# Two attention blocks of a gated layer: where the softmax sums are divided out, and how projections and norms are laid over the chunks

**Profile.** How to read it: one execution, slowest core, us unless ns; L and a number is a source line. 1 busy time by engine, 2 the same in 40 slices (tenths; PEclk the granted TensorE clock), 3 DMA queues, 4 the chain that set the end, 5 groups by cost and what they waited for, 6 DMA issues and landing times. The chain is left out here.

```text
span 1989.8 us, 50304 instructions
## 1 busy us (share of the span) xinstructions
PE 1686.4 (85%) x16824; PEld 1271.5 (64%) x16824; DVE 1354.1 (68%) x3874; ACT 1243.5 (62%) x5495; POOL 925.7 (47%) x1003
## 2 busy tenths in 40 slices
PE   3699999999997896799999999996998059999970
PEld 2366666767666665366666666665776059999970
DVE  1488888888876676377877777776675525676651
ACT  0488888888886442477777777774454036666650
POOL 3434334343310466455555555533222377775526
PEclk9899999999999998699999999999999569999995
DMA  3000000004300000000000000003100023434322
GB/s 85 12 7 13 7 7 12 7 13 131 89 2 2 1 1 4 4 5 3 5 4 3 5 3 5 2 2 105 30 28 22 19 86 118 119 112 124 103 85 80
DMA packets 111277, 72.91 MB, mean 37 GB/s; under 512 B 18208, under 2 KB 104224, under 8 KB 111072
## 3 DMA queue, kind: packets, MB, share of 16 engines
q1 hardware_dynamic: 97552, 46.92, 8.3%
q0 software_dynamic: 9824, 21.78, 3.7%
q10 hardware_dynamic: 3696, 1.58, 0.3%
HBM read 36.68 MB, written 33.55 MB: 35 GB/s over the span
## 5 line engine op out<-in xcount | busy, mean ns | idle before, releaser
L557 ACT ACTIVATE a_e<-a_ps_s,a_nmax 128x128 f32<-128x128 f32 (+1 forms) x2048 | 680.2, 376 | 173.3 <-DVE a_nmax L675 172.9
L557 ACT ACTIVATION_READ_ACCUMULATOR a_e<-a_ps_s,a_nmax 128x1 f32 x2048 | 485.4, 237 | 0.0
L411 PEld LDWEIGHTS a_ps_t<-ident,a_e 128*128 128x128 f32 (+1 forms) x2048 | 237.8, 146 | 201.6 <-issue 81.0
L675 DVE TENSOR_REDUCE a_nmax<-a_ps_s 128x4 f32<-128x512 f32 (+1 forms) x512 | 278.5, 576 | 107.5 <-PE a_ps_s L398 107.5
L411 PE MATMUL a_ps_t<-ident,a_e 128*128 128x128 f32 (+1 forms) x2048 | 312.4, 281 | 28.5 <-POOL a_e L897 17.6
L897 POOL TENSOR_TENSOR a_e<-a_e,a_rden 128x308 f32<-128x308 f32 x256 | 179.3, 701 | 245.0 <-DVE a_rden L699 243.6
L1648 ACT ACTIVATE moe_h<-moe_ps_h,moe_w 128x128 f32<-128x128 f32 x640 | 183.1, 369 | 99.7 <-PE moe_ps_h L1602 98.6
L688 DVE COPY a_eT<-a_ps_t 77x512 f32<-77x512 f32 x256 | 169.1, 679 | 66.1 <-PE a_ps_t L411 65.8
L684 DVE TENSOR_TENSOR a_eT<-a_ps_t,later 128x512 f32<-128x512 f32 x256 | 173.7, 679 | 31.7 <-PE a_ps_t L411 27.1
L1602 PE MATMUL moe_ps_h<-moe_xT,moe_w 128*128 128x128 f32 x1280 | 171.3, 277 | 5.5 <-ACT moe_xT L1638 4.0
L1525 POOL DMA_INDIRECT moe_back<-y_slots,slot x128 | 125.6, 981 | 104.3 <-DMA y_slots<-moe_y 38.7
(11 more groups left out here) (222 smaller groups left out, 2961.7 us busy)
## 6 DMA issues: line engine op xcount, KB each, us to landing
x_slots<-zeros SPq DMA_DIRECT2D x4, 2560.0 KB, 21.1
moe_x<-x_slots SPq DMA_DIRECT2D x160, 64.0 KB
y_slots<-moe_y SPq DMA_DIRECT2D x160, 64.0 KB
a_xin<-in_x SPq DMA_DIRECT2D x16, 256.0 KB, 2.8
a2m_xin<-in_x SPq DMA_DIRECT2D x16, 256.0 KB, 3.2
out<-xr POOLq DMA_DIRECT2D x8, 512.0 KB, 4.7
w<-in_W SPq DMA_DIRECT2D x1, 2048.0 KB, 8.2
w<-in_W SPq DMA_DIRECT2D x8, 256.0 KB, 4.2
```

The source lines that it names most:

```text
L411: last = nc.tensor.transpose(ps_t[j % 2][0:keys, bcols(b)], e[:, j, b, :], w.ident[:, :])
L557: last = nc.scalar.activation(e[:, j, b, :], ps_s[j][:, b * WIDE:b * WIDE + keys], ACT.Exp, bias=nmax[:, j, b:b + 1], accum_out=den[:, n % ...
L675: nc.vector.tensor_reduce(nmax[:, j, :], s, axis=AX.X, op=ALU.max, negate=True).then_inc(maxed, 1)
```

**Timings so far.**

| what | before |
|---|---|
| median of three executions | 1992.44 us |
| profiled execution, its own time | 1991.56 us |
| span of the profiled execution | 1989.8 us |
| PE busy | 1686.4 us (85%) |
| DVE busy | 1354.1 us (68%) |
| ACT busy | 1243.5 us (62%) |
| POOL busy | 925.7 us (47%) |
| chunks of a1, about | 70 us to 645 us |
| chunks of a2, about | 815 us to 1370 us |

**Computes.**

```python
def _mha(x, y, wq, wk, wv, li1_w, li1_b, ..., causal):
    xn = _ln(x, lnx_g, lnx_b)
    yn = _ln(y, lny_g, lny_b)
    q = jnp.einsum('bsc,hcd->bhsd', xn, wq)
    k = jnp.einsum('btc,hcd->bhtd', yn, wk)
    v = jnp.einsum('btc,hcd->bhtd', yn, wv)
    a = jax.nn.softmax(jnp.einsum('bhsd,bhtd->bhst', q, k) * D ** (-0.5), axis=-1)
    if causal:
        ...
        a = a * mask
    o = jnp.einsum('bhst,bhtd->bhsd', a, v)
    o = o.transpose(0, 2, 1, 3).reshape(x.shape[0], x.shape[1], H * D)
    x_out = x + o @ li1_w + li1_b
    ...

x = _ln(xx, ln1_g, ln1_b)
x = x + _mha(x, x, ..., causal=True)
x = _ln(x, ln2_g, ln2_b)
return x + _mha(x, ee, ..., causal=False)
```

**Modification.** Both blocks now scale the exponentials before they are turned. In a2 GpSimd scales all four heads of a chunk, in a1 it scales three and VectorE scales the fourth (`scale_last`); the chain of spread, transposition, copy and norm is gone from a1. Pieces get three banks: places B and C share one with the output projection, E shares the bank of the values, D shares one of the banks for turning. ScalarE takes k and q after the fourth exponential of a chunk. The norms of a later group are spread over other chunks on VectorE and GpSimd, and the output projection of a batch comes one chunk later.

```diff
+    pieces = [(-1, "C", "z", 0, "act")]
+    if not self_attn:
+        pieces += [(-1, "D", "y", 0, "act")]
+    pieces += [(0, "B", "q", 0, "act"), (0, "E", "k", 0, "act"), (0, "C", "q", 1, "act"),
+               (1, "B", "v", 0, "dve"), (1, "E", "k", 1, "act"), (1, "C", "q", 2, "act"), (1, "D", "v", 1, "dve"),
+               (2, "B", "v", 2, "dve"), (2, "E", "k", 2, "act"), (2, "C", "q", 3, "act"),
+               (3, "B", "v", 3, "dve"), (3, "E", "k", 3, "act")]
     piece_at = {(chunk, place): i for i, (chunk, place, *_) in enumerate(pieces)}
     NP = len(pieces)
+    BY_POOL = 3 if self_attn else 4
+    Z = 0
+    Y = 0 if self_attn else 1
...
+    def piece_in(n, where):
+        g, c = divmod(n, HC)
+        for k, chunk in ((g + 1, c), (g + 2, c - HC)):
+            if (chunk, where) in piece_at and k < G:
+                return k, piece_at[chunk, where]
+        return None
...
         def bank_of(g, i):
-            return first_banks[i % len(first_banks)] if g == 0 else ps_p
+            if g == 0:
+                return first_banks[i % len(first_banks)]
+            return {"B": ps_p, "C": ps_p, "E": ps_o, "D": ps_t[0]}[pieces[i][1]]
...
             def turn(n, j):
                 i = n * HPC + j
-                pe.wait_ge(e_scaled if SCALED else exped, i + 1)
+                if j < BY_POOL:
+                    pe.wait_ge(e_scaled, n * BY_POOL + j + 1)
+                else:
+                    pe.wait_ge(last_scaled, n + 1)
                 if i > 1:
                     pe.wait_ge(turned_out, i - 1)
+                if j == 2:
+                    wait_taken(n, "D")
                 for b in range(BG):
                     last = nc.tensor.transpose(ps_t[j % 2][0:keys, bcols(b)], e[:, j, b, :], w.ident[:, :])
...
-            def turn_rden(n):
-                pe.wait_ge(spread_out, n + 1)
-                sums_left(n)
-                for b in range(BG):
-                    wide = rden_wide[:, b, :, :].rearrange("p h d -> p (h d)")
-                    last = nc.tensor.transpose(ps_o[:, bcols(b)], wide, w.ident[:, :])
-                last.then_inc(rden_turned, 1)
...
-                if SCALED:
-                    sums_left(n)
-                else:
-                    pe.wait_ge(norm_done, n + 1)
+                if n > 0:
+                    pe.wait_ge(oT_done, n)
+                wait_taken(n + 1, "E")
                 for b in range(BG):
                     for j in range(HPC):
                         h = c * HPC + j
...
             def project_out(m):
                 g, b = divmod(m, BG)
-                bank = ps_s[b] if g == G - 1 else ps_o
-                pe.wait_ge(oT_done, min(m + HC, CHUNKS))
+                bank = ps_s[b] if g == G - 1 else ps_p
+                pe.wait_ge(oT_done, (g + 1) * HC)
+                if g < G - 1:
+                    wait_taken(m + HC + 1, "C")
...
+                if where == "B":
+                    if n > HC + 1:
+                        pe.wait_ge(xo_done, n - HC - 1)
+                    else:
+                        wait_taken(n - 1, "C")
+                elif where == "C":
+                    wait_taken(n, "B")
+                elif where == "D" and n >= 0:
+                    pe.wait_ge(turned_out, n * HPC + 1)
+                elif where == "E" and n > 1:
+                    pe.wait_ge(oT_done, n - 1)
+                piece(*found)
...
             def chunk(n):
-                place(n, "A")
-                if n > 0:
-                    turn(n - 1, HPC - 1)
-                if n > 1:
-                    values(n - 2)
-                turn(n, 0)
-                place(n, "B")
-                if n > HC:
-                    project_out(n - HC - 1)
-                turn(n, 1)
-                place(n, "C")
-                turn(n, 2)
-                place(n, "D")
-                if n > 0:
-                    turn_rden(n - 1)
-                if n + 1 < CHUNKS:
-                    scores(n + 1)
...
-            def chunk_scaled(n):
-                place(n, "A")
                 if n > 0:
                     turn(n - 1, 2)
                     turn(n - 1, 3)
+                if n > HC + 1:
+                    project_out(n - HC - 2)
                 if n > 1:
                     values(n - 2)
                 place(n, "B")
+                place(n, "E")
                 turn(n, 0)
-                if n > HC:
-                    project_out(n - HC - 1)
                 place(n, "C")
                 turn(n, 1)
                 place(n, "D")
...
-            def take_rden(n):
-                act.wait_ge(rden_turned, n + 1)
-                if n:
-                    act.wait_ge(oT_done, n)
-                nc.scalar.activation(norm[:, :], ps_o[:, :], ACT.Copy).then_inc(norm_done, 1)
...
             def chunk(n):
                 exps(n, 0)
-                place(n, "A")
                 exps(n, 1)
                 place(n, "B")
                 exps(n, 2)
-                fourth = (n % HC, "D") in piece_at
-                if fourth:
-                    place(n, "C")
                 exps(n, 3)
-                place(n, "D" if fourth else "C")
-                if n > 0 and not SCALED:
-                    take_rden(n - 1)
+                place(n, "E")
+                place(n, "C")
+                place(n, "D")
...
             def reciprocal(n, j):
                 dve.wait_ge(exped, n * HPC + j + 1)
                 nc.vector.reciprocal(rden[n % 2][:, j, :], den[:, n % HC * HPC + j, :]).then_inc(recip, 1)
+            def scale_last(n):
+                if BY_POOL == HPC:
+                    return
+                dve.wait_ge(recip, (n + 1) * HPC)
+                by = rden[n % 2][:, 3, :].unsqueeze(2).to_broadcast([P, BG, keys])
+                nc.vector.tensor_tensor(e[:, 3, :, :], e[:, 3, :, :], by, ALU.mult).then_inc(last_scaled, 1)
...
             def normalise(n):
                 g, c = divmod(n, HC)
-                if not SCALED:
-                    dve.wait_ge(norm_done, n + 1)
                 dve.wait_ge(valued, n + 1)
                 if c == 0 and g > 1:
                     dve.wait_ge(li1_done, (g - 1) * BG)
-                if SCALED:
-                    nc.vector.tensor_copy(oT[g % 2][:, c, :], ps_o[:, :]).then_inc(oT_done, 1)
-                else:
-                    nc.vector.tensor_tensor(oT[g % 2][:, c, :], ps_o[:, :], norm[:, :],
-                                            ALU.mult).then_inc(oT_done, 1)
+                nc.vector.tensor_copy(oT[g % 2][:, c, :], ps_o[:, :]).then_inc(oT_done, 1)
...
             def chunk(n):
                 g, c = divmod(n, HC)
-                ahead = exists(g + 2)
-                if n > 0:
-                    maxima(n, 0)
-                place(n, "A")
-                if n > 0:
-                    maxima(n, 1)
-                    reciprocals(n - 1)
-                    take_turned(n - 1, HPC - 1)
-                    maxima(n, 2)
-                if n > 1:
-                    normalise(n - 2)
-                if n > 0:
-                    maxima(n, 3)
-                place(n, "B")
-                take_turned(n, 0)
-                if n > HC:
-                    residual(n - HC - 1)
...
-            def chunk_scaled(n):
-                g, c = divmod(n, HC)
-                ahead = exists(g + 2)
                 if n > 0:
                     reciprocal(n - 1, 3)
-                    for j in range(3):
-                        maxima(n, j)
+                    scale_last(n - 1)
+                    maxima(n, 0)
+                    maxima(n, 1)
                     take_turned(n - 1, 2)
+                    maxima(n, 2)
+                if n > HC + 1:
+                    residual(n - HC - 2)
+                if n > 0:
                     take_turned(n - 1, 3)
                 reciprocal(n, 0)
                 if n > 1:
                     normalise(n - 2)
                 if n > 0:
                     maxima(n, 3)
+                reciprocal(n, 1)
                 place(n, "B")
-                reciprocal(n, 1)
                 take_turned(n, 0)
-                if n > HC:
-                    residual(n - HC - 1)
                 reciprocal(n, 2)
-                if ahead and c == 0:
-                    first_stats(g + 2, g % 2)
-                if ahead and c == 2:
+                if c == 1 and g + 2 < G:
                     second_stats(g + 2, g % 2)
+                if c == 3 and g + 3 < G:
+                    first_stats(g + 3, (g + 3) % 2)
                 take_turned(n, 1)
-                if ahead and c == 0:
-                    first_aggr(g + 2)
-                    first_var(g + 2)
-                if ahead and c == 2:
+                if c == 1 and g + 2 < G:
                     second_aggr(g + 2)
                     second_var(g + 2)
+                if c == 3 and g + 3 < G:
+                    first_aggr(g + 3)
+                    first_var(g + 3)
                 place(n, "D")
...
-            def spread(n):
```

(254 more changed lines are left out.)

4 lines of the change are left out of this document (1 added, 3 removed), and 6 rows, old and new, of the table pieces.

**Estimate beforehand.** The prediction took VectorE to become the bound of a1, with TensorE fullest in a2; savings of 22 us in a1 and 19 us in a2, together 41 us, gave 1952 us, with 1915 to 1996 us in 8 cases of 10.

**After the run.** Change in run time: +0.68%.

The changed kernel takes 2005.33 us, the median of six executions (2002.8 to 2008.5), against 1993.08 us before in the same comparison: ratio 1.0068, 95% interval 1.0056 to 1.0081. It is slower by 12 us. The profiled execution has a span of 2001.0 us, against 1989.8 us before.

A forecast was written before the change was run, and what follows sets the result against it.

The forecast's parts named there:

- TensorE loses the transpositions of the spread sums, 0.6 us for each chunk, and its floor falls to about 7.9 us: In a1, dropping these transpositions saves TensorE 20.4 us over 34 chunks, from 8.5 us busy per chunk to about 7.9.
- I price [the scaling] like the 512-wide multiply at 0.68 us: In a1, VectorE's scaling of the fourth head costs 0.68 us; with four reciprocals replacing one, together 1.1 us more.
- all norm steps at 1.05 us: In a1, GpSimd's norm steps, placed ahead of its scalings, take about 1.05 us each.
- VectorE then needs about 8.4 us ... I expect 8.45 us for a chunk: In a1, VectorE becomes the bound; a chunk falls from about 8.8 to 8.45 us, saving 22 us over 64 chunks.
- The way to the other side that I named, a chunk of 9.2 us: In a1, GpSimd's scaling loop and k's bank wait give 9.2 us chunks, about 2018 us; slower by over 0.5%: chance 0.15.
- GpSimd stayed under 70% busy as forecast: In a1, GpSimd takes three scalings of about 1.05 us for each chunk and stays under 70% busy.
- The second block gains 19 us, from TensorE's idle time and the waits around the one bank for pieces: In a2, three banks save 0.3 us for each of 64 chunks, 19 us, from TensorE's idle 5% and bank waits.

**Why the prediction was wrong.**

The prediction was 1952 us, faster; the kernel became slower, by 12 us. The main cause is the fourth head's scaling on VectorE in the first block. With that scaling alone left out (its head is then not divided) the kernel took 1958.58 us, 0.9825 of the time before, 46.8 us less than with it. Two steps of the prediction failed at this scaling: its price, and taking VectorE's busy time for the length of the chunk.

- **TensorE loses the transpositions of the spread sums, 0.6 us for each chunk, and its floor falls to about 7.9 us: right in kind.** With the fourth scaling left out, TensorE was busy 96% of a chunk of 8.3 us, 8.0 us. In the changed kernel itself nothing of this shows, as TensorE waits there: 91% busy in 9.1 us.
- **"I price [the scaling] like the 512-wide multiply at 0.68 us": this step failed.** The multiply that I took the price from has an operand in PSUM. The scaling reads both from SBUF, and so does GpSimd, whose norm steps run just then. It took 0.69 us where it met no norm step, came first, or found only a power step on 128x4 under way, and up to 1.64 us where one of the norm steps of 1.27 us was under way (the prediction counted all norm steps at 1.05 us): 1.13 us in the mean from 200 to 500 us, 1.08 us over the whole block. Making GpSimd's norm steps wait until the scaling was done brought it to 0.69 us nearly everywhere (741 ns at most) and the kernel to 1984.68 us: without the collision 20.7 us of the loss are gone.
- **"VectorE then needs about 8.4 us ... I expect 8.45 us for a chunk": this step failed too, as the chunk is longer than VectorE's busy time.** VectorE is busy 91% of 9.1 us, 8.3 us, near the forecast only by luck: about 0.4 us of it is the collision. With GpSimd's steps waiting, so without the collision, it was busy 8.0 us, and with the scaling left out 86% of 8.3 us, 7.2 us, no more than before the change (7.3 us), though it took four reciprocals for one. The changed kernel's VectorE also waits 26.0/32.9 = 0.8 us in each chunk for turns (the transpositions of the exponentials), and its list puts the scaling between the last exponential and the next first maximum, which ScalarE waits for: 2.1 us in each chunk, 1.05 us before. Without the collision the chunk was still 8.9 us, with VectorE busy only 90%. Those remaining 1984.68 - 1958.58 = 26.1 us are the price of the 0.69 us at this place, with the turn's wait for it and whatever GpSimd's waiting costs. The chunk stands 0.9 us above VectorE's busy time there, with waits between the engines in it. Moving the scaling behind two maxima, with the same work, cost 74.6 us, since TensorE's list then stood still at the turn of that head.
- **The way to the other side that I named, a chunk of 9.2 us, came in size but not in cause.** I put it on GpSimd's scalings being late and on k waiting for the bank of the values. GpSimd waited for VectorE ahead of each of its 99 scalings in 300 us. The wait of k, 0.96 us for each chunk, was nearly as long, 0.83 us, in the run without the fourth scaling, whose chunk took 8.3 us. GpSimd stayed under 70% busy as forecast (69% at most in three stretches of 100 us). It comes up as the likely holder only once it gets the fourth scaling too: 1983.05 us, with TensorE's weight loads for the turns waiting 43.2 us for it in 300 us, where it was 14.0 us.
- **The second block gains 19 us, from TensorE's idle time and the waits around the one bank for pieces: near in size, its cause not shown.** It gained 14.7 us from the first to the last exponential (558.5 to 543.8 us). ScalarE's wait ahead of k went away, 13.7 us in 300 us, but the wait ahead of q grew from 3.8 to 16.1 us. TensorE's idle time fell only from 15.9 to 13.9 us in 300 us. So the near number does not bear out the reason given for it, and no run changed this block alone.
- **The start was left out of the sum.** In the first block the first turn comes at 83.5 us where it came at 80.0 us, as the first scaling starts at 82.4 us, right behind norm steps of the next groups on GpSimd. The steady chunks, 64 x (9.11 - 8.78), give about 21 of the 27 us that the block lost; the start is part of the rest.

The scaling's length without a collision is as the Trainium skill, VectorE: DVE Perf Modes, in its section on the TRN2 errata, has it for an addition: 691 ns for a 512-wide fp32 tensor_tensor; the trace shows 691 to 693 ns for the short multiplications.

What stays open: how the 26.1 us divide between the later first maximum, the fourth turn's wait and GpSimd's waiting, as no run parted them. The traces point to the first maximum: ScalarE waited 61.6/33.8 = 1.8 us for it in each chunk without the collision, and 1.3 us without the scaling.

**What to carry to other kernels.**

Price an operation by a row with the same operands in the same memories, not only the same width: 0.68 us with one operand in PSUM became 1.13 us with both in SBUF beside a busy GpSimd. When work moves to the engine that is second fullest, look where in its list it lands: between a last exponential and a first maximum, 0.69 us without a collision cost 26.1/64 = 0.4 us of each chunk, and further back the next engine's list may stand still. If the colliding engine has slack, one wait on it can pay, here 20.7 us.

**What the runs showed of the hardware.**

- VectorE's multiplication of two SBUF operands, 128x512 fp32, and a 128x512 GpSimd elementwise step that is under way do not run side by side: 691 ns alone, 1.57 us when started 0.26 us after GpSimd's step of 1.27 us. The other way round, GpSimd's step of 1.27 us took 1.59 us when started behind VectorE.
- GpSimd's power step on 128x4, under way for 0.57 us, did not hold up the same multiplication, which took 0.69 us. The power step that starts right behind the multiplication took 1535 ns in the mean, where it took 1008 ns before the change.
- VectorE's multiplication by the mask, with one operand in PSUM, kept 682 ns in the mean in the same stretch, and 0.69 us where it ran beside GpSimd's work for its whole length.
